# GpSimd adds the exponentials of key blocks in pairs ahead of the softmax denominators

## The diff under test

The exponentials of blocks 0 and 1, 2 and 3, 4 and 5 of a half are added slot to slot by GpSimd, in eight pieces of 256 columns for each pair, once the products with v have read them. TensorE multiplies the three sums and the two slots of the last pair with ones, in one accumulation for each half in place of two, at quarters 21 and 22 and at 5 and 6. The slots rotate from half to half, and ScalarE waits for a pair's sum, or for the denominators, before it overwrites a slot. VectorE turns one denominator tile for each half and no longer adds parts. TensorE's order in a quarter becomes values, denominators, scores, row tile, piece, row tile, and ScalarE takes pieces between the two exponentials of a quarter. The projection's product of the residual with the identity becomes a transpose, ahead of the product with the weights. The pieces of the other layers move by some quarters in the schedule `AT`, of which only the entries for the denominators and sums are shown here.

```diff
-    SUMMED = ()
+    PAIRS, SUM_PARTS = 4, 8
+    SUMMED = (0, 1, 2)
...
-    AT = {'den1b': 0, 'den0a': 8, 'den0b': 16, 'den1a': 25, 'sum': (6, 10, 14, 18)}
+    AT = {'den1': 5, 'den0': 21, 'sum': (5, 9, 13, 19)}
...
-    DENOMINATORS = tuple((SHARED[n][0], SHARED[n][1], int(n[3]), "ab".index(n[4])) for n in ORDER if n[:3] == "den")
+    DENOMINATORS = tuple((SHARED[n][0], SHARED[n][1], int(n[3])) for n in ORDER if n[:3] == "den")
+    DEN_STEPS = ((0, (0, 1)), (1, (2, 3)))
+
+    def ring_slots(n):
+
+        slots = list(range(NKB))
+        for _ in range(n):
+            slots = slots[1::2] + slots[0::2]
+        return slots
...
-            def sum_pair(b, s):
-
-                pool.wait_ge(probs_used, 8 * b + s + 1)
-                even, odd = prob_groups[2 * (s % 4)], prob_groups[2 * (s % 4) + 1]
-                for h in (0, 2):
-                    g.tensor_tensor(even[:, h:h + 2, :], even[:, h:h + 2, :], odd[:, h:h + 2, :], ALU.add)\
-                     .then_inc(summed, 1)
+            def sum_pair(b, half, i):
+
+                n = 2 * b + half
+                pool.wait_ge(probs_used, PAIRS * n + i + 1)
+                slots = ring_slots(n)
+                even, odd = (prob_groups[slots[2 * i + k]].rearrange("p h n -> p (h n)") for k in (0, 1))
+                width = NH * HALF // SUM_PARTS
+                for c in range(SUM_PARTS):
+                    cols = slice(c * width, (c + 1) * width)
+                    last = g.tensor_tensor(even[:, cols], even[:, cols], odd[:, cols], ALU.add)
+                last.then_inc(summed, 1)
...
-                        if j == 0:
-
-                            before_half = 2 * b + half - 1
-                            if before_half >= 0:
-                                act.wait_ge(probs_used, 4 * before_half + kb // 2 + 1)
-                                act.wait_ge(den_turned, 2 * before_half + kb // 4 + 1)
+                        n = 2 * b + half
+                        if n >= 1 and kb in SUMMED:
+                            act.wait_ge(summed, len(SUMMED) * (n - 1) + SUMMED.index(kb) + 1)
+                        elif n >= 1 and kb <= PAIRS:
+                            act.wait_ge(den_ready, n)
+                        group = prob_groups[ring_slots(n)[kb]]
                         for i in range(2):
                             act.wait_ge(st_ready, 32 * b + 4 * s + j + i + 1)
-                            a.activation(prob_groups[kb][:, 2 * i:2 * i + 2, :].rearrange("p s n -> p (s n)"), st_pair[i],
+                            a.activation(group[:, 2 * i:2 * i + 2, :].rearrange("p s n -> p (s n)"), st_pair[i],
                                          ACT.Exp, scale=float(C) ** -0.5).then_inc(exp_done, 1)
+                            if i == 0:
+                                pieces(q, pair, p)
...
-            def turn_denominators(b, half, part_, pair, p):
-
-                n = 2 * (2 * b + half) + part_
-                ps = from_shared(f"den{half}{'ab'[part_]}", pair, p)
-
-                if positive(2 * b + half):
-                    dve.wait_ge(norm_done, 2 * b + half)
-                v.transpose(rden[:, :], ps[:, :]).then_inc(den_turned, 1)
-
-            def denominators(b, half, part_):
+            def turn_denominators(b, half, pair, p):
+
+                n = 2 * b + half
+                dve.wait_ge(den_ready, n + 1)
+                if positive(n):
+                    dve.wait_ge(norm_done, n)
+                v.transpose(rden[:, :], shared_ps[:, :]).then_inc(den_turned, 1)
+
+            def denominators(b, half):
 
                 n = 2 * b + half
                 first = rden[:, :].rearrange("p (b r) -> p b r", r=32)[:, :, 0]
-                dve.wait_ge(den_turned, 2 * n + part_ + 1)
-                if part_ == 0:
-                    v.tensor_copy(rcol[:, 0, :], first).then_inc(rden_step, 1)
-                    return
-                v.tensor_tensor(rcol[:, 1, :], rcol[:, 0, :], first, ALU.add).then_inc(rden_step, 1)
-                dve.wait_ge(rden_step, 3 * n + 2)
-                v.reciprocal(rcol[:, 2, :], rcol[:, 1, :]).then_inc(rden_step, 1)
-                dve.wait_ge(rden_step, 3 * n + 3)
+                dve.wait_ge(den_turned, n + 1)
+                v.reciprocal(rcol[:, :], first).then_inc(rden_step, 1)
+                dve.wait_ge(rden_step, n + 1)
                 v.transpose(rden[:, :].rearrange("p (b r) -> p b r", r=32),
-                            rcol[:, 2, :].unsqueeze(2).broadcast_to([P, HALF // 32, 32])).then_inc(rden_ready, 1)
+                            rcol[:, :].unsqueeze(2).broadcast_to([P, HALF // 32, 32])).then_inc(rden_ready, 1)
...
-                        t_.matmul(o, avn[:, k * P:(k + 1) * P], woT[:, :], start=True, stop=False)
-                        last = t_.matmul(o, x_res[:, k * P:(k + 1) * P], ident[:, :], start=False, stop=True)
+                        t_.transpose(o, x_res[:, k * P:(k + 1) * P], ident[:, :])
+                        last = t_.matmul(o, avn[:, k * P:(k + 1) * P], woT[:, :], start=False, stop=True,
+                                         skip_group_check=True)
...
-            def denominators(name, b, step):
-
-                half, part_ = int(name[3]), "ab".index(name[4])
-                i = 2 * part_ + step
-                if i in SUMMED:
-                    n = SUMMED.index(i) + len(SUMMED) * (2 * b + half)
-                    pe.wait_ge(summed, 2 * n + 2)
-                groups = (2 * i,) if i in SUMMED else (2 * i, 2 * i + 1)
-                for kb in groups:
-                    for h in range(NH):
-                        last = t_.matmul(shared_ps[HD * h:HD * h + HD, :], ones[:, 0:HD], prob_groups[kb][:, h, :],
-                                         start=(step == 0 and kb == groups[0]), stop=(step == 1 and kb == groups[-1]))
-                if step == 1:
-                    last.then_inc(shared_ready, 1)
+            def denominators(b, half, pairs):
+
+                n = 2 * b + half
+                slots = ring_slots(n)
+                for i in pairs:
+                    if i in SUMMED:
+                        pe.wait_ge(summed, len(SUMMED) * n + SUMMED.index(i) + 1)
+                    else:
+                        pe.wait_ge(probs_used, PAIRS * n + i + 1)
+                    groups = (2 * i,) if i in SUMMED else (2 * i, 2 * i + 1)
+                    for kb in groups:
+                        for h in range(NH):
+                            last = t_.matmul(shared_ps[HD * h:HD * h + HD, :], ones[:, 0:HD],
+                                             prob_groups[slots[kb]][:, h, :], start=(kb == 0),
+                                             stop=(kb == groups[-1] and i == PAIRS - 1))
+                if pairs[-1] == PAIRS - 1:
+                    last.then_inc(den_ready, 1)
...
+                group = prob_groups[ring_slots(2 * b + half)[kb]]
                 for h in range(NH):
                     rows_ = slice(HD * h, HD * h + HD)
-                    mm = t_.matmul(av_ps[rows_, :], v_sb[:, par, kb, rows_], prob_groups[kb][:, h, :],
+                    mm = t_.matmul(av_ps[rows_, :], v_sb[:, par, kb, rows_], group[:, h, :],
...
-                    if j % 2 == 0 and in_range(0, pair, p):
-                        b, _, par = image(0, pair, p)
-                        scores(b, par, s, j)
-                    row_tile(0)
                     if j % 2 == 1:
                         lag, sv = (steps_before(s, 1) if j == 1 else (0, s))
                         if in_range(lag, pair, p):
                             b, _, par = image(lag, pair, p)
                             values(b, par, sv, 1 if j == 1 else 0)
-                    if j % 2 == 1:
-                        row_tile(1)
-                    for first, lag, half, part_ in DENOMINATORS:
-                        if q == (first + 1) % QUARTERS and in_range(lag, pair, p):
-                            denominators(f"den{half}{'ab'[part_]}", image(lag, pair, p)[0], 1)
+                    for first, lag, half in DENOMINATORS:
+                        for later, pairs in DEN_STEPS:
+                            if q == first + later and in_range(lag, pair, p):
+                                if later == 0:
+                                    free_shared(f"den{half}", pair, p)
+                                denominators(image(lag, pair, p)[0], half, pairs)
+                    if j % 2 == 0 and in_range(0, pair, p):
+                        b, _, par = image(0, pair, p)
+                        scores(b, par, s, j)
+                    row_tile(0)
                     for name in at_quarter(q, pair, p):
-                        piece(name, pair, p)
-                    if j % 2 == 0:
-                        row_tile(1)
+                        if name[:3] != "den":
+                            piece(name, pair, p)
+                    row_tile(1)
```

(37 more changed lines are left out.)

## What the kernel has to compute

```python
xn = (x - run_mean) * (rsqrt(run_var + EPS) * gamma) + beta
q, k, v = einsum('oc,bchw->bohw', qkv_w, xn) + qkv_b        # 4 heads of 32
attn = softmax(einsum('bnchw,bncyx->bnhwyx', q, k) / sqrt(C))  # over 1024 keys
av = einsum('bnhwyx,bncyx->bnchw', attn, v)
x = x + einsum('oc,bchw->bohw', out_w, av) + out_b
t = tokens(x)
t = t + linear_attention(layernorm(t))       # 8 heads of 16, then kv = k^T v
t = t + top2_of_8_experts(layernorm(t))      # 128 -> 256 -> 128, gelu
```

## Where the time went without the edit

| what | value |
|---|---|
| median of three runs | 1997.79 us (1996.34 to 1998.63) |
| the profiled execution: its own time, its span | 1999.03 us, 1997.3 us |
| granted TensorE clock, mean | 0.939 |
| TensorE busy over the span | 1788.4 us, 90% |
| VectorE | 1304.1 us, 65% |
| ScalarE | 1062.8 us, 53% |
| GpSimd | 733.2 us, 37% |
| TensorE's share of the chain that ended last | 77% |

### Its profile

The page is one execution under the profiler, slowest core; times in us unless marked ns, Lnnn a source line. Parts: engine busy times, 40 slices in busy tenths (PEclk is TensorE's granted clock), DMA queues, the critical chain, the costliest instruction groups (busy, mean ns, idle before and its releaser), DMA issues.

```text
span 1997.3 us, 39636 instructions
## 1 busy us (share of the span) xinstructions
PE 1788.4 (90%) x12407; PEld 835.6 (42%) x12408; DVE 1304.1 (65%) x3797; ACT 1062.8 (53%) x1898; POOL 733.2 (37%) x755
## 2 busy tenths in 40 slices
PE   5999999999999999999999999999953788999934
PEld 2223333343434433343334333343342677777722
DVE  6556676777777776777777776777555454555435
ACT  1555465555546565555646555554631566676612
POOL 1110114142423414142433414141445577777720
PEclk7999999999999999999999999999965899999955
DMA  2202203030312203030311303030114455433369
GB/s 72 64 12 54 53 22 98 12 88 12 88 38 61 70 29 99 12 88 12 88 46 53 77 22 98 1 88 1 46 35 132 137 155 162 148 111 110 102 193 320
DMA packets 130827, 155.29 MB, mean 78 GB/s; under 512 B 19679, under 2 KB 93171, under 8 KB 130689
## 3 DMA queue, kind: packets, MB, share of 16 engines
q1 hardware_dynamic: 113408, 117.76, 21.8%
q0 software_dynamic: 16896, 35.69, 5.3%
q10 hardware_dynamic: 384, 0.00, 0.0%
HBM read 65.03 MB, written 55.84 MB: 61 GB/s over the span
## 4 chain that ended last, share of the span: by engine, by line
PE 77%; DVE 10%; issue 4%; DMA 3%; SPq 3%; ACT 2%; POOL 1%; DVEq 0%; POOLq 0%; ACTq 0%
PE psum L1602 12%; PE psum L1556 12%; PE psum L1538 12%; PE psum L1575 11%; PE psum L1651 6%; PE psum L1664 6%; DVE rowmax L1182 5%; PE psum L1404 3%; PE psum L1559 2%; DMA y_scratch<-avn,d_tile 2%; PE psum L1478 2%; PE psum L1457 2%; PE psum L1444 2%; PE psum L1432 1%; PE psum L1433 1%
## 5 line engine op out<-in xcount | busy, mean ns | idle before, releaser
L1182 DVE TENSOR_REDUCE rowmax<-psum 128x1 f32<-128x512 f32 x1024 | 675.5, 681 | 238.4 <-PE psum L1602 237.4
L1602 PE MATMUL psum<-arena 128*128 128x512 bf16 x1024 | 363.5, 391 | 39.7 <-DVE rowmax L1182 33.0
L776 ACT ACTIVATE probs<-psum 128x1024 f32<-128x1024 f32 x256 | 248.2, 1021 | 263.5 <-PE psum L1559 251.7
L776 ACT ACTIVATE arena<-psum 128x1024 f32<-128x1024 f32 x256 | 247.7, 1019 | 173.3 <-PE psum L1559 173.3
L1602 PEld LDWEIGHTS psum<-arena 128*128 128x128 bf16 x1024 | 92.4, 98 | 528.9 <-DVE rowmax L1182 359.0
L599 POOL DMA_INDIRECT sorted_scratch<-rows,slot_idx x256 | 250.4, 978 | 166.0 <-DVE slot_idx L1169 90.9
L1556 PE MATMUL psum<-qk 32*128 32x512 f32 x2048 | 296.7, 649 | 1.2 <-ACT probs L776 0.8
L589 POOL CAST part<-qk 128x512 bf16<-128x512 f32 x62 | 39.1, 630 | 425.9 <-ACT qk L711 425.4
L1651 PE MATMUL psum<-qk 128*128 128x256 f32 x544 | 151.4, 402 | 23.9 <-DVE qk L1318 17.2
L1664 PE MATMUL psum<-probs 128*128 x1088 | 155.8, 287 | 1.3 <-ACT probs L844 0.8
L672 POOL DMA_INDIRECT y_scratch<-xn,d_tile x136 | 132.8, 977 | 55.0 <-issue 46.7
(11 more groups left out here) (201 smaller groups left out, 2455.2 us busy)
## 6 DMA issues: line engine op xcount, KB each, us to landing
arena<-part SPq DMA_DIRECT2D x256, 128.0 KB, 2.7
qk<-sorted_scratch SPq DMA_DIRECT2D x136, 144.0 KB
probs<-y_scratch SPq DMA_DIRECT2D x64, 256.0 KB, 5.0
x_in<-in_x_dram SPq DMA_DIRECT2D x16, 512.0 KB, 3.7
x_res<-in_x_dram SPq DMA_DIRECT2D x16, 512.0 KB, 4.6
t_scratch<-t SPq DMA_DIRECT2D x16, 512.0 KB
arena<-t_scratch SPq DMA_DIRECT2D x8, 1024.0 KB
out_dram<-probs SPq DMA_DIRECT2D x32, 256.0 KB, 5.2
```

What stands on the lines that cost most here:

```text
L776: a.activation(prob_groups[kb][:, 2 * i:2 * i + 2, :].rearrange("p s n -> p (s n)"), st_pair[i], ACT.Exp, scale=float(C) ** -0.5).then_inc ...
L1182: v.tensor_reduce(rowmax[:, half, kh, h, j:j + 1], ps[:, :], AX.X, ALU.max)\
L1602: t_.matmul(ps[:, :], qs1[:, par, h, qb * P:(qb + 1) * P], ks1[:, par, h, kh * HALF:(kh + 1) * HALF], start=True, stop=True)\
```

## Measured

New time over old: 0.9772, so faster.

The changed kernel took 1953.12 us (median of 8 runs, 1946.62 to 1955.66) against 1998.77 us (8 runs of the kernel before): a ratio of 0.9772, 95% interval 0.9758 to 0.9786, or 45.7 us less. The forecast of 1902 us and its range up to 1950 us were missed on the slow side.

A forecast was written before the change was run, and what follows sets the result against it. The prediction took TensorE to bound the attention stage: 7.7 us less an image, 123 us for 16, less 25 us of returning waits, gave 1998 - 123 + 25 = 1900 us. It forecast 1902 us, 8 in 10 between 1872 and 1950.

The forecast's parts named there:

- TensorE bounds the stage: Attention stage: TensorE is busy 96.04 of 98 us, VectorE 74.41, GpSimd 35.97; work removed from TensorE shortens the program.
- Three of eight denominator groups: Denominators on TensorE in attention: an image's 128 records take 15.4 us, and removing three eighths saves 5.8 us.
- the residual's transpose saves 1.9 us an image: Projection on TensorE: 16 records of 0.194 us (3.1 us) become 8 of 0.15 us (1.2 us).
- 25 us come back as waits for row maxima: TensorE in attention: VectorE's share rises to about eight tenths, so waits for row maxima grow by 25 us.
- the adds cost GpSimd 31 to 46 us an image and fit: GpSimd in attention: 48 pieces of 0.64 to 0.96 us bring it to 70 to 85 of 81 us; lower likelier.
- the way to the other side: Attention: pieces stop VectorE while they run, 97 us against 89 an image, about 2125 us; chance of slower 0.07.
- a gain of 98 us: Whole program: 123 us removed from TensorE, less 25 us of returning waits, taking 1998 us to 1900 us.

## Review

### Why the prediction missed on the slow side

The main cause: the adds on GpSimd cost the program 38.6 us, because GpSimd's work on SBUF holds up VectorE's small operations there, and TensorE waits for VectorE. With the adds cut to one column, everything else as in the changed kernel, the kernel took 1914.5 us in place of 1953.1 us. With the same sums in one add of 2048 columns in place of eight of 256 it took 2112.9 us: a maximum of two 128x16 tiles on VectorE, 0.16 us before, took 10.83 us there and TensorE stood 9.55 us behind it.

The holding has two forms, and both are in the changed kernel's trace. In the images between 500 and 1000 us TensorE stands 0.93 us for the negated row maxima, whose three VectorE operations met the adds (about 0.7 us each), and 0.45 to 0.50 us behind a VectorE operation that met a 1.93 us product of GpSimd's own, pushed there by the adds. How the 38.6 us divide is open: with forty adds of one column for each pair, which occupy GpSimd as long but hold VectorE hardly at all, the kernel still took 1949.5 us, since they push GpSimd's products onto VectorE's operations as well.

- That TensorE bounds the stage and that work taken from it shortens the program: right. Three of eight denominator groups were said to be worth 5.8 us an image. Two groups take 1.85 us of TensorE's timeline, so 96 fewer are 89 us (5.6 an image).
- That the residual's transpose saves 1.9 us an image: right in kind, mis-sized. The term took each line's busy time as its share of the engine, but the instructions overlap. The timelines of TensorE, before and then after, tell it by the starts:

```profile
780.54 0.38 PE L1432 MATMUL psum<-woT,avn 128*128 128x128 f32 x2
780.77 0.39 PE L1433 MATMUL psum<-ident,x_res 128*128 128x128 f32 x2
780.99 0.39 PE L1432 MATMUL psum<-woT,avn 128*128 128x128 f32 x2
```
```profile
667.78 0.27 PE L1445 MATMUL psum<-ident,x_res 128*128 128x128 f32 x1
667.89 0.39 PE L1446 MATMUL psum<-woT,avn 128*128 128x128 f32 x2
668.12 0.27 PE L1445 MATMUL psum<-ident,x_res 128*128 128x128 f32 x1
```

  A block went from 0.45 to 0.34 us; 128 blocks save 14 us, not 30. So about 103 us left TensorE, not 123.
- That 25 us come back as waits for row maxima, since TensorE runs ahead of VectorE: about right without the adds (103 us removed, 84.3 us gained with the adds cut to one column, 19 us back; the waits for row maxima alone grew by 14 us there, from 33.0 to 47.2).
- That the adds cost GpSimd 31 to 46 us an image and fit: right. A piece took 0.69 us, 33 us an image, and GpSimd was busy 72 of 98 us.
- The step that failed: the adds' cost was booked on GpSimd alone. The same mechanism stood in the prediction as the way to the other side, at its extreme: VectorE stopped for the whole 31 us an image, 2125 us in all, with a chance of 0.07. That extreme did not occur: the row reductions, which read PSUM, took 681 ns before and after. But a part of it should have been in the sum. An image has 48 pieces, and the small VectorE operations became longer in the mean by 0.1 to 0.3 us: `rowm` from 164 to 378 ns, `negm` from 246 to 468 and from 229 to 427, the 128 prefix sums from 164 to 267. Over the program VectorE was busy 48.7 us more than with the one-column adds.
- The new order of TensorE had no term in the sum. With the order of before put back, and nothing else changed, the kernel took 2027.5 us, so the gain rests on the order too; what it is worth without the adds was not tried.

In numbers: the sum had a gain of 98 us. Of these 16 were never there, since the transposes saved 14 us and not 30, and 39 came back through the adding. That leaves 43, a few us from the 45.7 us measured.

The Trainium skill, "SBUF — State Buffer", section "Who interferes with whom", says that a VectorE instruction with two SBUF inputs contends with a GpSimd instruction that reads SBUF, that one with at most one SBUF input outside the two-port modes does not, and that a `tensor_scalar` in a two-port mode contends with any. The trace agrees for two inputs and for PSUM: the 128x16 maximum with two SBUF inputs is held by adds (0.73 in place of 0.16 us) and not by memsets put in their place (0.17 us), and the reductions from PSUM are not held. The `tensor_scalar` for `negm` was held by the memsets too (9.23 us); that it ran in a two-port mode is not shown by any trace here. The same section says that the loser is blocked for the whole instruction of the other. Here that fits the pieces of 256 columns (0.7 us each time), but the measured block could be of several instructions: 10.83 us over two adds of 2048 columns and a product, 9.23 us over 16 memsets of 0.47 us and a product.

### What to carry to other kernels

Before work goes to an idle GpSimd, look for what VectorE does on SBUF in that stretch: here the price of the transfer was not GpSimd's busy time but the small VectorE operations that stand on the way to the bounding engine, held by the new work or by GpSimd's older products that it moves. Cut such GpSimd work into short instructions (256 columns against 2048 were worth 160 us here) and keep its long ones away from the chain that TensorE waits for. When work is taken from a bounding engine, read its saving from the distances between starts in the timeline, not from a line's busy time, and look at the order that the engine keeps: here the same adds with TensorE's old order were 30 us slower than the kernel before.

### What the runs showed of the hardware

- A VectorE operation that waits for GpSimd's side does not always get in at the next boundary between two GpSimd instructions. Between adds of 256 columns it did (0.73, 0.67 and 0.68 us in a row), but a `tensor_scalar` waited 9.23 us through 16 memsets of 0.47 us and one product, and a `tensor_tensor` 10.83 us through two adds of 4.5 us and a product. What decides this was not tried.
- One add of 2048 columns took 4.53 us (2.2 ns a column), eight of 256 took 5.5 us (2.7), and forty of one column 5.75 us (0.14 us each), so pieces of 256 columns cost GpSimd about a fifth more than one add.
- Work of GpSimd that only writes did not lengthen a VectorE operation with two SBUF inputs: the sum of two 128x128 tiles took 0.29 us among memsets and 0.71 us among adds.
- Where TensorE waited more, its granted clock was lower too: 0.943 over the program in the changed kernel, 0.922 with the old order, 0.917 with the memsets and 0.902 with one add for each pair. A part of what those three lost may lie there; no run separates it.
